# Five fillers ahead of the first position centring instead of three behind it, in an eight-core transformer layer

**Trace summary.** How to read it: one execution, slowest core, us unless ns; L and a number is a source line. 1 busy time by engine, 2 the same in 40 slices (tenths; PEclk the granted TensorE clock), 3 DMA queues, 4 the chain that set the end, 5 groups by cost and what they waited for, 6 DMA issues and landing times.

```text
span 62.2 us, 1640 instructions; the slowest of 8 cores (60.0 to 62.2 us)
## 1 busy us (share of the span) xinstructions
PE 56.2 (90%) x624; PEld 44.5 (72%) x624; DVE 37.8 (61%) x123; ACT 34.5 (55%) x94; POOL 22.3 (36%) x53
## 2 busy tenths in 40 slices
PE   4999999979999898949979989999997999999940
PEld 1373998946648687749727678888995987899930
DVE  0108407435974914895995937999930579998220
ACT  4304162053669558499787965779533388783200
POOL 5721402825848329960499228400000320000000
PEclk9999999999999999999999999999999999999999
DMA  0599999999999920000000000000000000000001
GB/s 0 123 142 298 254 287 334 338 275 319 302 342 311 374 100 0 0 11 11 0 0 0 0 0 11 5 0 0 0 0 0 0 0 0 0 11 0 0 0 42
DMA packets 2172, 6.05 MB, mean 97 GB/s; under 512 B 370, under 2 KB 1140, under 8 KB 1780
## 3 DMA queue, kind: packets, MB, share of 16 engines
q1 hardware_dynamic: 2164, 5.94, 31.7%
HBM read 5.88 MB, written 0.07 MB: 96 GB/s over the span
## 4 chain that ended last, share of the span: by engine, by line
PE 87%; ACT 6%; issue 2%; DVE 1%
PE ps L558 12%; PE ps L295 11%; PE ps L523 7%; PE ps L526 6%; PE ps L529 6%; PE ps L542 4%; PE ps L478 4%; PE ps L375 3%; PE ps L320 3%; PE ps L344 2%; PE ps L459 2%; PE ps L434 2%; PE ps L469 2%; PE ps L449 1%; PE ps L301 1%
## 5 line engine op out<-in xcount | busy, mean ns | idle before, releaser
L295 PE MATMUL ps<-const-bfloat16-1.0 128*128 128x512 bf16 x20 | 7.6, 504 | 0.8 <-PEq L1207 0.8
L758 ACT ACTIVATE tanh_f<-ps,st_half_t 128x256 f32<-128x256 f32 x16 | 7.1, 470 | 1.6 <-PE ps L529 1.0
L814 POOL TENSOR_TENSOR w_lo<-w_sb,w_hi 128x512 fp32r<-128x512 f32 x6 | 7.4, 1268 | 0.0
L523 PE MATMUL ps<-w_hi,nT_hi 128*128 128x512 f32 x16 | 6.7, 418 | 0.7 <-ACT nT_hi L625 0.7
L1129 DVE SCALAR_TENSOR_TENSOR h_f<-ps,rt_w,a_f 128x256 f32<-128x256 f32 x16 | 7.0, 476 | 0.0
L526 PE MATMUL ps<-w_lo,nT_hi 128*128 128x512 f32 x16 | 6.4, 402 | 0.0
L529 PE MATMUL ps<-w_hi,nT_lo 128*128 128x512 f32 x16 | 6.0, 392 | 0.0
L1124 DVE SCALAR_TENSOR_TENSOR a_f<-tanh_f,ps 128x256 f32<-128x256 f32 x16 | 5.9, 413 | 0.0
L625 ACT ACTIVATE hT_f<-ps 128x512 f32<-128x512 f32 (+1 forms) x8 | 4.4, 545 | 2.6 <-PE ps L542 1.6
L880 POOL TENSOR_TENSOR st_half_t<-st_ms,power 128x1 f32<-128x1 f32 x2 | 1.1, 550 | 11.9 <-DVE st_ms L1112 9.5
L295 PEld LDWEIGHTS ps<-const-bfloat16-1.0 128*128 128x128 bf16 x20 | 2.0, 114 | 3.6 <-issue 2.9
(11 more groups left out here) (220 smaller groups left out, 123.6 us busy)
## 6 DMA issues: line engine op xcount, KB each, us to landing
w_sb<-in_w SPq DMA_DIRECT2D x3, 1024.0 KB, 13.0
woutT_sb<-in_w_outT SPq DMA_DIRECT2D x1, 512.0 KB, 7.2
wq_sb<-in_w_q SPq DMA_DIRECT2D x1, 512.0 KB, 8.4
gates_sb<-in_gates SPq DMA_DIRECT2D x1, 320.0 KB, 4.4
ups_sb<-in_ups SPq DMA_DIRECT2D x1, 320.0 KB, 5.6
downs_sb<-in_downs SPq DMA_DIRECT2D x1, 320.0 KB, 6.4
wqkv_sb<-in_w_qkv SPq DMA_DIRECT2D x1, 192.0 KB, 6.4
att_sb<-in_att SPq DMA_DIRECT2D x1, 192.0 KB, 6.6
```

Of the source, the lines that this page charges most:

```text
L295: pe.matmul(ps[:, bank, :], ones[:, 0:P], ones, start=True, stop=True)
L523: pe.matmul(ps[:, GU_BANKS[e], :], nT_hi[:], w13_hi[:, e, :], start=True, stop=False)
L758: act.activation(tanh_f[:, e, :], ps[:, GU_BANKS[e], 0:F], ACT.Tanh, scale=st[l]["half_t"][:]).then_inc(s["tanh_f"], 1)
L814: pool.tensor_tensor(w13_lo[:, e, :], w13_sb[:, e, :], w13_hi[:, e, :].bitcast(F32), ALU.subtract).then_inc(s["w13_lo"], 1)
```

**Timings so far.**

| what | value |
|---|---|
| time, median of 3 runs | 64.14 us (63.4 to 64.55) |
| the profiled execution's own time | 63.92 us |
| its span, slowest core (core 0) | 62.2 us |
| spans of cores 1 to 7 | 61.8, 60.0, 61.7, 61.2, 62.0, 61.4, 60.2 us |
| mean granted TensorE clock, each core | 1.000 |
| PE busy, core 0 | 56.2 us (90%) |
| DVE, ACT, POOL busy, core 0 | 37.8, 34.5, 22.3 us |
| fillers (L295), core 0 | 20 matmuls, 7.6 us |

**Computes.**

```python
x = x + attn(cond_moe(x, cond_64))
x = x + ffn(cond2_attention(x, mask, null_kv=cond_64))

# in cond_moe: router and experts
logits = (x @ wt.T + repeat(g @ wg.T)) / 2
topk_w, topk_idx = top_k(softmax(logits), 2)
gp = leaky(x @ w_gate[e]); up = x @ w_up[e]
y = sum_e weight[e] * ((gp * up) @ w_down[e]) + shared

# in cond2_attention: bias by relative position
h = silu(ln(pos @ w0 + b0, g0))
h = silu(ln(h @ w1 + b1, g1))
h = h @ w2 + b2
bias = h[i - j + n - 1]
```

**Patch.** The fillers of this place move from behind the first centring to ahead of it, and are five instead of three. They still write bank 7, and nothing else is changed.

```diff
-WARM = {"start": 7, "gates": 3, "scores": 3, "softmax": 3}
+WARM = {"start": 7, "gates": 5, "scores": 3, "softmax": 3}
...
             pe.wait_ge(s["cond"], 1)
             pe.matmul(ps[:, 0, 0:E], cond_sb[:].rearrange("p b k -> p (b k)"), early_at("wg", G),
                       start=False, stop=True).then_inc(s["logits"], 1)
+            warm(WARM["gates"], 7)
             rel_center(0)
-            warm(WARM["gates"], 7)
             pe.wait_ge(d["gates"], 16)
```

**Forecast.** TensorE bounds the kernel, part of its work at half the matmul rate. Core 0's first turn moves from 9.6 to 8.7 us, 0.9 us gained, which the slowest core keeps: 63.2 us, range 62.4 to 64.4 us.

**Effect.** The edit saved 0.62% of the run time.

| | before | after |
|---|---|---|
| time, median of 20 runs | 63.84 us (63.4 to 64.66) | 63.38 us (62.99 to 64.05) |
| ratio to before | | 0.9938, 95% interval 0.9916 to 0.9961 |
| span of the slowest core, profiled execution | 62.2 us (core 0) | 61.5 us (core 5) |
| start of the first turn (L306), earliest to latest core | 7.56 to 9.61 us | 7.74 to 8.79 us |
| cores that ran the gate matmuls (L320) in about 1.9 us | 5 of 8 | none |

In a second job on one chip, with four kernels beside each other, the same kernel stood at 0.989 (0.9853 to 0.9927) of before, 63.28 against 63.96 us. Medians here are over all runs, while ratios leave out slow runs, those over 1.5% above the fastest of the same kernel among them.

What follows compares the result with a forecast made beforehand.

Steps and rivals of the forecast that it cites:

- an earlier rise of TensorE from its half to its full rate: Five unbroken fillers from the end of the logits, about 0.6 us earlier, bring the rise before 6.5 us on late cores.
- The chain of squares, inverse root and scaling holds the turn until about 8.7 us: Behind the centring, ending near 6.6 us on core 0, this chain takes some 2.1 us before the first turn.
- Core 4 loses about as much: First turn on core 4 at 8.5 against 7.7 us, but its span is 61.2 us against 62.2 us.
- The slowest core decides, so about 0.9 us is left: Core 0's first turn moves from 9.6 to 8.7 us; its 0.9 us gain is the kernel's, despite core 4's loss.
- The way to the slower side: Rise stays late on one core, which pays two more fillers at 0.45 us each: 65.0 us; slower by over 2%: 0.09.

**Why the prediction was right in its mechanism and too large in its size.**

The prediction gave 63.2 us (62.4 to 64.4) for a measured 63.38 us. It expected the gain from an earlier rise of TensorE from its half to its full rate on the cores that were late, and that is the main cause of the measured 0.6%. It took 0.9 us for the size, and the medians moved by 0.46 us (63.84 to 63.38 us), or 0.68 us in the second job.

**What the change does, shown.** Before, five of eight cores ran the four first gate matmuls in 1.9 us and three in 1.05 to 1.16 us; after the change all eight took 1.16 us, and in a second profile again all eight. It takes both halves of the change; each of the next three counts is from one profiled execution. Moving the fillers ahead but keeping three took 63.89 us, 1.001 of before, with three late cores. Making them five but leaving them behind the centring took 64.64 us, 1.0105 of before, with six late cores. Putting the centring between the third and the fourth of the five gave 64.55 us, 1.0092, with four. So of 24 cores in these three kernels 13 were late, and of 24 with at least five fillers in one row directly behind the logits (the changed kernel twice, and once with seven) none was. The order and the number bring the gain together, and neither alone.

**The two rates.** The granted clock in the rows reads 1.000 on late and early cores alike; what tells them apart are the durations, 1.9 against 1.16 us for the same matmuls, which I take as the two levels of 1.2 and 2.4 GHz. The rise does not come at the same time on all cores: in the one execution of the kernel before, core 2 already ran the first logits matmul in 0.28 us at 3.76 us, where core 0 needed 0.43 us, and core 0 was at the full rate only after the gate matmuls, with PE busy without a gap from 0.83 us on. The Trainium skill, "TensorE: Matmul & The Clock Gate", Part 1, says that the monitor that lifts the throttle runs freely, does not restart with the kernel, and that the transition point therefore varies. The traces agree that the moment varies, here from core to core of one execution, and by more than the ±500 ns that the same passage names: from 3.8 to above 9 us before, and from 3.6 to about 6.2 us in the two profiles of the changed kernel. The 6.2 us is an estimate: the last core's five fillers took 2.04 us in place of 1.26 us, so 2 x 0.78 = 1.56 us of them, from 4.66 us on, ran at the half rate.

**"The chain of squares, inverse root and scaling holds the turn until about 8.7 us": mis-sized.** On core 0 the turn came at 8.15 us. The inverse root on GpSimd took 0.56 us in place of 0.83 us, now that it no longer ran beside a wide operation of VectorE (the last section has the numbers), and was ready at 7.65 us; what ScalarE finished last before the scaling was the second leaky activation, at 7.85 us, which follows the gate matmuls. The chain was thus hidden behind the gates, by 0.2 us, and 1.8 us lay between the end of the centring and the turn in place of 2.1 us. That the latest turn of all, 8.79 us on core 6, comes so near the forecast is in part luck: there the five fillers took 1.99 us in place of the expected 1.6 us, the centring ended at 7.0 us in place of 6.6 us, and the shorter rest made up for it.

**"Core 4 loses about as much": wrong in size.** The early cores were expected at 8.5 us instead of 7.7 us. The four that had risen before the fillers after the change, cores 1, 2, 4 and 7, turned at 7.74 to 8.04 us, where the three early cores of before turned at 7.56 to 7.66 us. At the full rate five fillers take 1.26 us, and on core 1 the gate matmuls then still waited 0.27 us for their weights. By the prediction's own numbers this step also spoke against its sum: core 4, at 61.2 us before, would have ended at 62.0 us with 0.8 us more, behind the 61.3 us that it expected of core 0, and only 0.2 us would have been left. The small loss on the early cores kept that from happening.

**"The slowest core decides, so about 0.9 us is left": the step that missed.** The turn does carry through to the end: in the kernel before the span less the start of the turn is 52.2 to 52.6 us on seven cores, and in the kernel after 52.3 to 52.5 us on the six cores without an idle spell of TensorE in the bias matmuls (L397). The latest turn moved from 9.61 to 8.79 us, so by turns alone the slowest core would have ended at 61.2 us instead of 62.2 us, a gain of 1.0 us (0.8 us by the turns themselves). But core 5 ended at 61.5 us with a turn at 8.37 us, because of 0.64 us of idle TensorE inside the bias matmuls, at a fixed place of its instruction stream (the last section says more). In the second profile it is core 2, 61.9 us, with 0.76 us. Before, the longest spell struck core 4 (1.03 us) and cost nothing, since that core turned at 7.66 us, 1.9 us ahead of the latest; core 0, the slowest, lost 0.35 us at the same place. The change narrows the range of the turns from 2.05 to 1.05 us, so such a delay sets the slowest core more easily. In the two profiles of the changed kernel that took 0.3 and 0.4 us of the 0.9 us: the slowest core ended that much behind the one with the last turn. How much of the rest of the gap lies in the moments of the rise that other executions draw is only argued: the slowest core of the changed kernel ranged from 61.3 to 62.3 us over 20 executions, with a median of 61.7 us, and from 60.9 to 62.4 us over the ten of the second job, with 61.5 us, against a median of 62.2 us over 25 executions of the kernel before; the traces cover two executions of the changed kernel.

The prediction also started from 64.14 us, the median of three runs; with 20 the kernel before stands at 63.84 us. The two errors, 0.3 us in the base and 0.44 us in the gain, went in opposite directions and largely cancel in the predicted time.

**The way to the slower side** was that a core stays late and pays two more fillers. It did not happen in the changed kernel, but with five fillers behind the centring it did: six late cores, gate matmuls 0.85 us later, 64.64 us.

**What to carry to other kernels.**

In this kernel warm-up fillers paid only where they brought the rise of TensorE's clock forward; elsewhere each was a delay. Put them in one row behind the last required work, keep small matmuls out of their midst, and judge them on all cores rather than the slowest: here the count of late cores (5 before; 3 with three ahead, 6 with five behind, 4 with the five split and 4 without any; none after) says what happened, which a single time does not. Where the time is that of the slowest of eight cores, a gain on the latest cores is worth at most the distance to the next thing that holds up a core.

**What the runs showed of the hardware.**

- TensorE can be busy without a recorded gap and still stay at the half rate. On core 7 of the kernel without fillers at this place it did so through centring, gate matmuls (2.08 us), spreads and shared ups (0.80 us), from 4.66 us to beyond 9 us, with no idle time recorded.
- The granted clock in the profile reads 1.000 while matmuls run at the half rate. The fixed-size fillers are the better clock: 1.46 us for three at the half rate, 0.82 us at the full rate.
- The idle spell in the bias matmuls stands at one place of TensorE's instruction stream. Between matmuls it is recorded on 18 of 64 profiled cores, with 0.16 to 1.19 us, and it ended at moments from 19.5 to 22.4 us. But the 24 rows of that sequence always split in the same way for a given number of fillers at the place of the change: 15 before and 9 behind it without fillers, 12 and 12 with three, 10 and 14 with five, 8 and 16 with seven. Each filler more moves it one row forward. The timelines of PE without fillers (core 7) and with seven (core 5):

```profile
20.67 0.42 PE L397 MATMUL ps<-rel_bd,main_sb 128*32 128x64 f32 x15
21.72 0.33 PE L397 MATMUL ps<-rel_bd,main_sb 128*32 128x64 f32 x9 [0.63 <-issue]
```

```profile
20.64 0.32 PE L397 MATMUL ps<-rel_bd,main_sb 128*32 128x64 f32 x8
21.55 0.43 PE L397 MATMUL ps<-rel_bd,main_sb 128*32 128x64 f32 x16 [0.59 <-issue]
```

  So it hangs on a count of instructions and not on data or a time. On 13 more cores the same place shows only between the weight loads, with 0.07 to 0.40 us from one start to the next, so it held up 31 of 64 cores. The traces also point to its cause. They hold each core's transfers of code, 16 KB each (queue q8). On every one of the 64 cores the first load behind the place starts 2.2 us or more after the start of the first of these; on the 31 with a gap it starts 2.2 to 2.5 us after it, and once 2.9 us. In the kernel before, this transfer started at 18.36 us on core 4 and at 17.32 us on core 7, and the first load behind the place at 20.65 and 19.57 us. That the gap is a wait for the next piece of code is an inference from this, if a strong one. Why the transfer starts late on some cores, perhaps behind the weight transfers, stays open; no run here took those away. The Trainium skill, "Runtime: NRT & Kernel Launch", "Instruction fetch mechanics", says that an engine's instruction memory is refilled in blocks and that crossing a boundary is mostly hidden. If the gap is such a crossing, it was hidden on 33 of 64 cores here and cost the others up to 1.46 us between the starts of two loads, against 0.01 to 0.04 us elsewhere in the sequence.
- The inverse root on GpSimd, one element on 32 partitions, took 0.83 us on all eight cores before and 0.56 us on all eight after. The traces show what goes with it: VectorE's operation on 128x512 elements that spreads the routing weights (L937, 0.49 us). In all eight traces the inverse root took 0.56 us on the 35 cores where the two did not overlap, 0.62 to 0.65 us where they overlapped by 0.20 to 0.23 us, 0.81 us at 0.39 us, and 0.83 us at the whole 0.49 us. The change moved the inverse root behind it. In the kernel before (timeline of DVE, core 0) it ran from 6.15 to 6.98 us beside this:

```profile
6.47 0.48 DVE L937 TENSOR_SCALAR w_wide<-rt_kept,rt_inv 128x512 f32<-128x512 f32 x1
```
